# A token tower with attention and gated feed-forward: new engine orders, and bias columns on their own semaphore

**Profile.** One profiled execution on the slowest core, in us unless ns is written; L12 is line 12 of the kernel. 1 busy time (PEld: TensorE's weight loads), 2 busy tenths in 40 slices (PEclk: granted clock), 3 DMA queues, 4 the chain that ended last, 5 costly groups with the idle time before them and its releaser, 6 DMA issues.

```text
span 275.4 us, 5977 instructions; the slowest of 8 cores (269.2 to 275.4 us)
## 1 busy us (share of the span) xinstructions
PE 252.4 (92%) x2026; PEld 170.2 (62%) x2026; DVE 214.2 (78%) x540; ACT 171.3 (62%) x263; POOL 159.7 (58%) x207
## 2 busy tenths in 40 slices
PE   8849999889998899999999999998899998968895
PEld 3638887555544536476666675675567556448894
DVE  6342777999898868989897698979986794467976
ACT  7364335246894745675868869167987676764780
POOL 3624775556672262465797534979984575757300
PEclk9995999999999869999999999999999999999999
DMA  4894172072054135105310531542163112000013
GB/s 86 187 271 127 50 212 72 13 218 56 21 169 111 33 111 149 51 28 146 102 25 20 173 101 53 177 125 66 25 180 76 43 41 79 4 1 0 2 38 114
DMA packets 19811, 24.47 MB, mean 89 GB/s; under 512 B 6869, under 2 KB 11174, under 8 KB 19782
## 3 DMA queue, kind: packets, MB, share of 16 engines
q1 hardware_dynamic: 18054, 19.78, 25.7%
q0 software_dynamic: 768, 2.75, 3.8%
q10 hardware_dynamic: 960, 1.57, 2.0%
HBM read 7.31 MB, written 2.20 MB: 35 GB/s over the span
## 4 chain that ended last, share of the span: by engine, by line
PE 48%; SPq 14%; DVE 13%; DMA 12%; issue 5%; POOL 4%; ACT 3%; POOLq 1%; DVEq 0%; ACTq 0%
PE ps_pv L466 9%; SPq L314 7%; PE ps_L L576 4%; PE ps_L L521 4%; SPq L377 3%; DMA y<-y_raw 3%; DMA bqk<-in_b_qk 2%; DVE rowmax L859 2%; PE ps_A L452 2%; PE ps_C L435 2%; DMA qs<-maxT 2%; DMA inv_rows<-inv_dram 2%; PE ps_C L452 2%; PE ps_C L499 2%; PE ps_A L499 2%
## 5 line engine op out<-in xcount | busy, mean ns | idle before, releaser
L1005 POOL TENSOR_SCALAR_AFFINE_SELECT probs<-probs 128x512 f32<-128x512 f32 x64 | 40.7, 647 | 50.4 <-ACT probs L654 50.2
L654 ACT ACTIVATE probs<-ps_A 128x1024 f32<-128x1024 f32 (+2 forms) x44 | 38.4, 873 | 12.3 <-PE ps_A L452 11.8
L466 PE MATMUL ps_pv<-probs,vx 128*17 128x128 f32 (+3 forms) x512 | 44.4, 447 | 0.5 <-POOL probs L1005 0.5
L865 DVE CUSTOM_DVE_ANT_0 ps_C<-ps_C,cst 128x512 f32<-128x512 f32 (+1 forms) x54 | 33.5, 661 | 4.4 <-PE ps_C L435 4.3
L865 DVE CUSTOM_DVE_ANT_0 ps_B<-ps_B,cst 128x384 f32<-128x384 f32 (+1 forms) x44 | 26.0, 631 | 3.5 <-PE ps_B L435 3.1
L654 ACT ACTIVATE probs<-ps_C 128x1024 f32<-128x1024 f32 (+2 forms) x27 | 24.2, 896 | 5.7 <-PE ps_C L452 4.0
L654 ACT ACTIVATE probs<-ps_B 128x1024 f32<-128x1024 f32 (+2 forms) x25 | 22.1, 883 | 8.5 <-PE ps_B L452 6.7
L1013 POOL DMA_INDIRECT emb<-in_table,row_id x16 | 16.1, 1009 | 7.7 <-DVE row_id L882 3.5
L466 PEld LDWEIGHTS ps_pv<-probs,vx 128*17 128x17 f32 x512 | 10.5, 96 | 15.7 <-issue 9.0
L452 PE MATMUL ps_A<-qs,ks 64*128 64x128 f32 (+3 forms) x118 | 19.0, 360 | 0.6 <-ACT probs L654 0.4
L865 DVE CUSTOM_DVE_ANT_0 ps_A<-ps_A,cst 128x512 f32<-128x512 f32 (+1 forms) x30 | 18.5, 656 | 0.6 <-PE ps_A L435 0.6
(11 more groups left out here) (364 smaller groups left out, 686.5 us busy)
## 6 DMA issues: line engine op xcount, KB each, us to landing
qs<-qk_hi SPq DMA_DIRECT2D x28, 128.0 KB, 2.6
ks<-qk_hi SPq DMA_DIRECT2D x28, 128.0 KB, 2.5
ks<-qk_lo SPq DMA_DIRECT2D x14, 128.0 KB, 2.5
qs<-qk_lo SPq DMA_DIRECT2D x14, 128.0 KB, 2.4
y<-y_raw SPq DMA_DIRECT2D x48, 32.0 KB
inv_rows<-inv_dram SPq DMA_DIRECT2D x12, 128.0 KB
out_h<-gate SPq DMA_DIRECT2D x6, 256.0 KB, 2.4
probs<-in_w_qkv SPq DMA_DIRECT2D x1, 768.0 KB, 5.6
```

Source lines behind the costliest of these rows:

```text
L466: mm = pe.matmul(ps_pv[32 * hd:32 * hd + D + 1, P * sbk:T], vx[par][:, sbk, HG * g + hd, :], probs[sbk][:, hd % 2, hd // 2, :], start=(sbk ...
L654: act.activation(to, src, ACT.Exp, scale=SCALE).then_inc(emptied[SLOT[item, key]], 1)
L865: dve.tensor_tensor_reduce(out=src, in0=src, in1=mask[:, T - width:T], scale=1.0, scalar=LOWEST, op0=ALU.add, op1=ALU.max, accum_out=rowma ...
L1005: pool.affine_select(out=diag, in_=diag, compare_op=ALU.is_ge, fill=0.0, base=0, pattern=[[0, HG], [1, P]], channel_multiplier=-1).then_in ...
```

**Starting point.**

| What | Value |
|---|---|
| time, median of 3 runs (lowest, highest) | 277.4 us (274.48, 285.53) |
| the profiled execution: time, span of its slowest core | 277.25 us, 275.4 us |
| TensorE matmuls busy | 252.4 us (92%), 2026 instructions |
| VectorE busy | 214.2 us (78%) |
| ScalarE busy | 171.3 us (62%) |
| GpSimd busy | 159.7 us (58%) |
| spans of the 8 cores | 269.2 to 275.4 us |
| mean granted TensorE clock of the cores | 0.975 to 0.994 |

**Computes.**

```python
h = sum_i where(bucket i, t_i[x - lo_i] @ w_i)          # three tables, 256 wide
# attention, 16 heads of 16, T = 512
a = layernorm(h)
q, k, v = (a @ w.T + b for w, b in ((wq, bq), (wk, bk), (wv, bv)))
q, k = rope(q), rope(k)
att = softmax(causal(q @ k.T / sqrt(16)))
h = h + (att @ v) @ wp.T + bp
# feed-forward, x_prev is x one token earlier
x = layernorm(h)
xr = mu_r * x + (1 - mu_r) * x_prev
xk = mu_k * x + (1 - mu_k) * x_prev
r = sigmoid(xr @ W_r.T)
h = h + r * (square(relu(xk @ W_k.T)) @ W_v.T)
```

**Change tried.** All five lists in `ORDER` are replaced by others with other orders, other PSUM slots, and for some units another engine (`EITHER` and the layer norm's scaling may run on either of two). The numbers of the main units are the same; the filling matmuls keep their number and are placed otherwise. The load of the bias columns of q and k (`bqk`, 2 KB) moves from behind the load of the q, k and v weights to the head of the queue, in front of the list, with a semaphore of its own; ScalarE's unit `wqkv` waits for the weights alone, and VectorE's first R and I units for the bias. Of the lists the heads are shown, and the end of TensorE's.

```diff
-NTOK, NQKV, NREST = 2, 2, 7
+NTOK, NREST = 2, 7
...
     "sp": (
-        "loadqkv.0 loadrest.0 neg.0 loadrope.0 loadtri.0 sh0.0 sl0.0 mh.0 ml.0 sh1.0 sl1.0 mh.1 ml.1 yo.0 mh.2 ml.2 sl0.1 "
+        "loadqkv.0 loadrest.0 loadrope.0 neg.0 sh0.0 loadtri.0 sl0.0 sl1.0 mh.0 ml.0 sh1.0 mh.1 ml.1 yo.0 mh.2 ml.2 sh0.1 "
...
     "pe": (
-        "warm.0 E0.0@B E1.0@L h0.0@A E2.0@B E3.0@A h1.0@C x0.0@B E1.1@L E0.1@C v0.0@A E2.1@C x1.0@L bias.0@B R0.0@L I0.0@C "
-        "E0.2@B E3.1@L h0.1@A h1.1@L E1.2@A R1.0@B E3.2@A h0.2@C v1.0@B I1.0@C x0.1@A x1.1@L E2.2@B M0.0@C M1.0@A M2.0@B "
+        "warm.0 E0.0@C E1.0@L h0.0@A E2.0@B E3.0@A h1.0@L E0.1@A E1.1@C x0.0@B v0.0@L E2.1@C x1.0@B bias.0@A R0.0@L I0.0@A "
+        "h0.1@C E3.1@L E0.2@B h1.1@A E1.2@B R1.0@L E3.2@B I1.0@C h0.2@A v1.0@L E2.2@B x0.1@A x1.1@L M0.0@B M2.0@C M1.0@A "
...
-        "V0.15 Z0.3@C Y.14@B V1.15 V2.15 V3.15 Y.15@C fill0.16@1 fill5.16@1 z1.2@A Z1.3@B p0.3@L p1.3@B r0.2@L r1.2@C z0.3@B "
-        "z1.3@A k0.2@C k1.2@L fill4.16@1 r0.3@B r1.3@C o0.2@A k0.3@L k1.3@A o1.2@B o0.3@C o1.3@L fill2.16@2 fill1.16@3 "
+        "Y.14@C V1.15 V2.15 V3.15 Z0.3@A Y.15@B z1.2@C Z1.3@B r0.2@L p0.3@A p1.3@L k0.2@A r1.2@B fill4.16@1 fill0.16@1 z0.3@L "
+        "z1.3@C k1.2@A fill1.16@3 r0.3@A r1.3@L k0.3@C o0.2@B k1.3@L o1.2@A o0.3@L o1.3@C fill5.16@1 fill2.16@2 "
...
     "act": (
-        "qset.0 E0.0 E1.0 h0.0 E2.0 E3.0 wqkv.0 n10.0 h1.0 x0.0 E0.1 E1.1 E2.1 x1.0 v0.0 wrest.0 E3.1 hi0.0 E0.2 h0.1 h1.1 "
+        "qset.0 E0.0 E1.0 h0.0 E2.0 E3.0 wqkv.0 n10.0 h1.0 x0.0 E1.1 E0.1 v0.0 x1.0 E2.1 wrest.0 h0.1 E0.2 E3.1 hi0.0 h1.1 "
...
     "dve": (
-        "idx.0 vset.0 kset.0 s10.0 wqkv.0 s11.0 x0.0 n11.0 x1.0 bias.0 R0.0 I0.0 add0.0 wrest.0 lo0.0 s10.1 s11.1 n10.1 R1.0 "
+        "idx.0 kset.0 s10.0 wqkv.0 s11.0 x0.0 n11.0 x1.0 bias.0 R0.0 I0.0 wrest.0 add0.0 lo0.0 s10.1 s11.1 n10.1 R1.0 I1.0 "
...
     "pool": (
-        "gather0.0 gather1.0 gather2.0 gather3.0 gather0.1 gather1.1 gather2.1 p10.0 p11.0 gather3.1 gather0.2 hb0.0 hb1.0 "
+        "gather0.0 gather1.0 gather2.0 gather3.0 gather0.1 gather1.1 gather2.1 p10.0 gather3.1 gather0.2 p11.0 hb0.0 hb1.0 "
...
                 sp.wait_ge(gathered[1], 16)
                 sp.dma_start(stage, w_qkv.rearrange("(k p) c -> p k c", p=P)).then_inc(qkv_in, 16)
-                sp.dma_start(bqk[:], b_qk).then_inc(qkv_in, 16)
...
             sp.dma_start(wtok[0:EL, EC - 1, :], w_tok[(EC - 1) * P:EW, :]).then_inc(tok_in, 16)
+            sp.dma_start(bqk[:], b_qk).then_inc(bqk_in, 16)
...
             elif item == "wqkv":
-                act.wait_ge(qkv_in, 16 * NQKV)
+                act.wait_ge(qkv_in, 16)
...
                 if b == 0:
-                    dve.wait_ge(qkv_in, 16 * NQKV)
+                    dve.wait_ge(bqk_in, 16)
```

More of the change, by code:

```diff
@@ L233, in tower @@
         minus_half = sb("minus_half", [P, TB])
-        ids_in, tok_in, eye_in, tri_in, qkv_in, rope_in, rest_in = (
-            sem(f"{x}_in") for x in ("ids", "tok", "eye", "tri", "qkv", "rope", "rest"))
+        ids_in, tok_in, eye_in, tri_in, qkv_in, bqk_in, rope_in, rest_in = (
+            sem(f"{x}_in") for x in ("ids", "tok", "eye", "tri", "qkv", "bqk", "rope", "rest"))
         gathered = [sem(f"gathered{j}") for j in range(TB)]
```

**After the run.** Slower: a run takes 2.6% more time than it did.

The changed kernel took 283.15 us (median of 4 runs, 281.89 to 284.64) where the kernel before took 276.32 (median of 4): a ratio of 1.0257, with a 95% interval from 1.0141 to 1.0373. It is slower, as both intervals lie above 1; whether by more than 2% they leave open. The forecast was 273.0 and a range up to 278.0. Measured once more on another occasion it was 282.46 us against 276.97, ratio 1.0169 (1.0032 to 1.0305). The first ratio leaves out one slow run of each kernel (285.53 and 282.59 us), the latter with one die at a lower clock, and takes in a fifth run of the changed kernel, 280.95 us.

The account below looks back on a forecast made before the run. The prediction took TensorE to bound the kernel, busy 92% of the span. Its terms summed as 277.4 - 1.9 - 1.5 - 1.0 = 273.0 us, with a range of 268.5 to 278.0.

Parts of the forecast that it names:

- TensorE bounds the kernel: Whole kernel: TensorE busy 92% of the span, 252.4 of 275.4 us; a new order wins only idle or low-clock time.
- 1.9 us come back at the start: Start: without the wait for the bias, ScalarE's split of the weights starts near 14, not 15.87 us, gaining 1.9 us.
- half of the 3 us of half clock at the start come back, 1.5 us: At 20 to 26 us: a shorter gap may keep the clock up; of up to 3 us, half counted, 1.5 us.
- the net gain of 1 us from the reorder: At 92 to 101 and 245 to 276 us: reordered maxima, exponentials and hand-overs win 1 us net.
- The strongest way to the other side: Middle: new 2 to 3 us gap, then half clock; 3 + 3 us, near 279 us; over 2% slower: 0.08.

**Why the prediction was wrong.**

The main cause of the measured outcome: in the changed order SyncE, which issues one transfer in about 0.6 us and works without a break for long stretches, issues transfers for the inverse sums ahead of two sets that TensorE is about to need: the row maxima of group 3 and the copies of q and k for the second half of the third sequence. TensorE then stands for 1.4 to 2.3 us at 92 us and for 1.9 to 3.5 us at 164 us, on all eight cores. After the first wait all eight ran 6.8 us or more at 1.2 GHz, after the second seven ran 3.4 or 6.8 us. With only these transfers moved behind the ones that are needed, and everything else of the change kept, the time fell from a ratio of 1.0257 (second measurement: 1.0169) to 1.0064, from 283.15 and 282.46 us to 277.96. The first place mended alone gave 1.0100, the second alone 1.0152. In the mean span of the cores, over the runs that the ratios use, about 3.3 of the 5.0 us that the change cost came back, so this is the main cause and not the only one.

Step by step:

- That TensorE bounds the kernel, and an order can win or lose only idle time and half clock, held. The work stayed the same (2026 matmuls), and the time at half clock per core went from 7.4 to 16.3 us in the profiled executions.
- That 1.9 us come back at the start, with the wait for the bias gone, was wrong. The bias change alone gave 276.62 us, ratio 1.0016 (0.9974 to 1.0057): at most 0.3% is gained, where 1.9 us are 0.7%. The row that showed ScalarE waiting 2.31 us for the bias was of one core: over the eight cores that wait was 0, 0, 0.39, 1.52, 0, 1.03, 1.36 and 2.31 us, 0.8 us in the mean. With the bias out of the way, four cores of the changed kernel wait 0.48 to 1.36 us for the 768 KB of weights themselves, and on three others, where these come early, the wait moves to GpSimd. The forecast let the weights land near 14 us, while they land between 13 and 16 us by core.
- That half of the 3 us of half clock at the start come back, 1.5 us, was not seen. The clock fell at the start on six cores before, on five in the changed kernel, and the slowest core ran at 0.50 from 20 to 26 us in both.
- The step that turned the forecast round is the net gain of 1 us from the reorder. It has the wrong sign, and it put the cost of SyncE's new list at nothing without a reason. I had looked at TensorE's idle time in the old trace and given the new order the benefit of the doubt, without following SyncE's list, which is part of the change. The page of the kernel before had SyncE's issuing (SPq) in second place in the chain of work that ended last: `PE 48%; SPq 14%; DVE 13%; DMA 12%`. As the bias change alone moved the mean span by only -0.2 us, the reorder cost about 5 us of it.
- The strongest way to the other side was that the new order opens a gap of 2 to 3 us in the middle, after which the clock halves, near 279 us. That is what happened, twice over; I gave slower by over 2% a chance of 0.08. The price per gap in it, 3 + 3 us, was too high: in the profiled executions, between the copies out of two groups that enclose the gap, mending the first gap gave 3.6 and 3.8 us, mending the second 2.5 and 2.9 us.

The Trainium skill, DMA: Bandwidth & Descriptors, section "Issuing engines are not separate DMA queues", says that issuing from several engines saves only sequencer time, which is usually small beside the transfer. Here it isn't small: 18 transfers in a row, at about 0.6 us each, stand ahead of the last one that TensorE needs at the second place, and a single one of these copies lands 2.4 to 4.4 us after its issue. The measurement decides.

Still open is the 0.6% that is left with both places mended. In its profiled execution that kernel copies out group 7 2.5 us sooner than the kernel before and then loses 4.4 us up to group 9; which unit does it was not tried. Two candidates stand in its traces and not in those of the kernel before: a third wait for the low copies of q, 0.4 to 1.1 us at 84 to 88 us on all eight cores, and 3.4 us at half clock between 52 and 61 us on five. How much of each gap's price is the wait and how much the clock was not separated either: the two went away together in the profiled executions. And at the second place the needed copies of q also landed later (median 3.8 us after issue on core 5, before 2.4, mended 2.5), right behind two 128 KB broadcasts of inverse sums; how much of the wait is issuing and how much is slower landing stays open, as moving these transfers removed both.

**What to carry to other kernels.**

An in-order queue that issues transfers is an engine like the others: at 0.6 us each, count the transfers that stand ahead of the one that the critical engine needs next, and put those with slack (here the inverse sums) behind it. A gap of 2 us in TensorE may cost more than itself, by the half clock that follows: here mending a wait of 1.4 to 2.3 us gave back 3.6 to 3.8. And a wait read on the slowest core is that core's: look at all of them before taking it off the time.

**What the runs showed of the hardware that I had not expected.**

GpSimd's pair of shift operations on 128x1 took 0.50 us alone and 2.07 to 2.11 us when VectorE's subtraction of two 128x1536 tensors (1.76 us) began during them. The changed kernel on core 5, timeline:

```profile
14.69 2.07 POOL L1026 TENSOR_SCALAR ln_shift<-ln_mv,ln_rstd 128x1 f32<-128x1 f32 x2
14.91 1.80 DVE L891 TENSOR_TENSOR wqkv_lo<-probs,wqkv_hi 128x1536 fp32r<-128x1536 f32 x1 [1.47 <-ACT wqkv_hi L764]
16.80 1.09 ACT L631 ACTIVATE xn<-h,ln_shift,ln_rstd 128x256 f32<-128x256 f32 x2 [1.92 <-POOL ln_shift L1026]
```

The pair ends at 16.76, just after VectorE at 16.71. So with the split starting at 13.40 instead of 15.42 on this core, the transposes of xn still start at 18.03, as before. The Trainium skill, SBUF — State Buffer, section "SBUF: two separate sides", says that VectorE and GpSimd take a shared pair of ports as an exclusive lock for a whole instruction, and that a VectorE operation with two inputs in SBUF takes it too; by that rule GpSimd's second operation waits for VectorE to end, and the trace agrees.

The same program on eight cores meets its first loads at quite different times: in one execution of the changed kernel the weights for q, k and v had landed by 13.10 us on one core and kept ScalarE waiting until 15.59 on another; in one of the kernel before they had landed by 14.01 us on one core, and the bias behind them was waited for until 15.87 on another.
